# Chunked scan: the half of the rows that sends, stacked with both ranks into one product per level, against a zero-padded product per level and rank

**Profiler page.** How to read it: one execution, slowest core, us unless ns; L and a number is a source line. 1 busy time by engine, 2 the same in 40 slices (tenths; PEclk the granted TensorE clock), 3 DMA queues, 4 the chain that set the end, 5 groups by cost and what they waited for, 6 DMA issues and landing times. The chain is left out here.

```text
span 649.6 us, 8299 instructions
## 1 busy us (share of the span) xinstructions
PE 515.3 (79%) x2607; PEld 415.1 (64%) x2607; DVE 401.0 (62%) x961; ACT 237.8 (37%) x561; POOL 269.8 (42%) x273
## 2 busy tenths in 40 slices
PE   3966716999999999577899999949889976397750
PEld 2633315888888787455688888736679876297740
DVE  4539986989889998575443625076922335554537
ACT  2772600131221322235422343333047646144433
POOL 0005741678787777346233354031001001267743
PEclk9997857999999999868999999969969995599985
DMA  7000010000000000040000000060000010111222
GB/s 250 1 1 0 0 41 1 2 0 1 1 1 2 0 1 1 5 157 2 0 2 0 0 0 0 0 266 1 0 2 1 1 35 22 53 45 54 50 81 82
DMA packets 17430, 18.84 MB, mean 29 GB/s; under 512 B 4240, under 2 KB 14608, under 8 KB 17008
## 3 DMA queue, kind: packets, MB, share of 16 engines
q1 hardware_dynamic: 15920, 15.36, 7.2%
q0 software_dynamic: 1472, 3.02, 1.8%
HBM read 14.77 MB, written 3.60 MB: 28 GB/s over the span
## 5 line engine op out<-in xcount | busy, mean ns | idle before, releaser
L803 PE MATMUL terms_psum<-x_scaled,scores 128*128 128x256 f32 x512 | 115.9, 381 | 1.2 <-DVE terms L897 1.2
L803 PEld LDWEIGHTS terms_psum<-x_scaled,scores 128*128 128x128 f32 x512 | 95.6, 191 | 13.0 <-issue 1.4
L675 POOL TENSOR_TENSOR x_scaled<-x_heads,source_scale 128x512 f32<-128x512 f32 x62 | 66.9, 1109 | 9.0 <-PEq L138 9.0
L257 POOL TENSOR_TENSOR x_res<-x_res,layer_out 128x128 f32<-128x128 f32 x48 | 22.9, 506 | 108.4 <-ACT layer_out L250 108.1
L1053 PE MATMUL hidden_psum<-hidden_high,mlp_weights_high 128*128 128x512 f32 x128 | 51.9, 405 | 6.6 <-ACT gelu_out L1124 2.6
L1053 PE MATMUL hidden_psum<-hidden_low,mlp_weights_high 128*128 128x512 f32 x128 | 50.5, 395 | 0.0
L1053 PE MATMUL hidden_psum<-hidden_high,mlp_weights_low 128*128 128x512 f32 x128 | 50.4, 394 | 0.0
L870 DVE TENSOR_TENSOR terms<-terms_psum,target_scale 128x768 f32<-128x768 f32 (+1 forms) x32 | 34.7, 1085 | 19.0 <-PE terms_psum L808 19.0
L666 POOL TENSOR_TENSOR terms<-terms 128x768 f32<-128x768 f32 x15 | 27.2, 1816 | 45.4 <-DVE terms L870 45.4
L675 DVE TENSOR_TENSOR x_scaled<-x_heads,scale_psum 128x512 f32<-128x512 f32 x75 | 46.0, 679 | 0.0
L1850 ACT ACTIVATE expert_hidden<-slot_up_psum,slot_vecs 128x128 f32<-128x128 f32 x92 | 26.2, 368 | 45.1 <-PE slot_up_psum L1809 45.1
(11 more groups left out here) (297 smaller groups left out, 1201.9 us busy)
## 6 DMA issues: line engine op xcount, KB each, us to landing
expert_w<-in_ew1T SPq DMA_DIRECT2D x1, 2048.0 KB, 7.9
expert_w<-in_ew2T SPq DMA_DIRECT2D x1, 2048.0 KB, 13.2
x_res<-in_L_attn_x SPq DMA_DIRECT2D x4, 256.0 KB, 3.8
level_mask<-in_level_masks SPq DMA_DIRECT2D x1, 1024.0 KB, 10.3
mlp_late_weights<-in_h1T SPq DMA_DIRECT2D x1, 1024.0 KB, 5.5
mlp_late_weights<-in_h2T SPq DMA_DIRECT2D x1, 1024.0 KB, 8.9
rows<-payload SPq DMA_DIRECT2D x2, 512.0 KB, 3.2
layer_out<-routed SPq DMA_DIRECT2D x4, 256.0 KB, 3.7
```

The costliest lines, as they stand in the source:

```text
L257: self.nc.gpsimd.tensor_tensor(self.x[:, c, :], self.x[:, c, :], self.ao[:, c, :], ALU.add).then_inc(self.sem("x_added"), 1)
L675: return engine.tensor_tensor(heads(xs[:, k, level, :]), heads(p.xb[:, c, :]), e, ALU.mult)
L803: nc.tensor.matmul(p_terms[:, l, :], gm[:, k, j, r, :], xs[:, k, j, r * DI:(r + 1) * DI], start=(n == 0), stop=(n == len(parts) - 1))
```

**Starting point.**

- time, median of 3 runs: 652.27 us (650.86 to 652.97)
- profiled execution: 652.45 us, its span 649.6 us, granted clock 0.892
- busy in the span: PE 79%, DVE 62%, POOL 42%, ACT 37%
- terms on TensorE (line 803): first product at 106.3 us, last at 264.7 us
- 148 to 188 us: PE busy 40.00, DVE 35.28, POOL 31.30, ACT 8.76 us; clock 1.00; DMA share 0.00

**Computes.**

```python
sg = jnp.einsum('bclgn,bcmgrn->bclmgr', Cc, Bgc) * SCALE
sb = jnp.einsum('bclgn,bcmgrn->bclmgr', Cc, Bbc) * SCALE
dg = dmat.reshape(B, NC, L, L, G, E)      # exp(cum_l - cum_m) below the diagonal
y_intra = jnp.einsum('bclmgr,bclmge,bcmgerp->bclgep', sg, dg, xgc) + jnp.einsum('bclmgr,bclmge,bcmgerp->bclgep', sb, dg, xbc)
...
_, Sprev = jax.lax.scan(step, zeros, (cdec, st))
y_inter = SCALE * jnp.einsum('bclgn,bclge,bcgenp->bclgep', Cc, dec_in, Sprev)
y = (y_intra + y_inter).reshape(B, T, D_INNER)
y = _rms(y * jax.nn.silu(z))
return y @ W_out
```

**Patch.** Rows of x go to DRAM after the projection and come back, for each tile and level, in an order in which the 64 sending rows of r=0 and the 64 of r=1 fill the 128 partitions. The pair scores of a tile are copied to SBUF, stored to DRAM, and read back seven times in the same orders, so that one 128-deep product does a level. A row's own source keeps two products, with scores masked by the identity. The masks and source factors are laid out in the stacked order: for the factors TensorE applies selections (`stacked_columns`) that GpSimd prepares, and seven more products spread the weight w. Pair scores are made three tiles ahead instead of one.

```diff
@@ -312,10 +312,13 @@
             p.es = p.sb(m, "source_scale", [P, LEV + 2, NT, H])
             p.et = p.sb(m, "target_scale", [P, LEV, NT, H])
             p.cd = p.sb(m, "chunk_decay", [N, NT, H])
-            p.gmask = p.sb(m, "level_mask", [P, LEV + 1, R, P])
+            p.gmask = p.sb(m, "level_mask", [P, LEV, P])
+            p.x_kept = nc.dram_tensor("x_kept", (NT, R, P, DI), F32, kind="Internal").ap()
+            p.scores_kept = nc.dram_tensor("scores_kept", (NT, R, P, P), F32, kind="Internal").ap()
             with ExitStack() as m1:
                 p.rest = p.sb(m1, "proj_rest", [P, NT, REST])
                 p.tri = p.sb(m1, "triangles", [P, 2 * LEV, P])
+                p.stacked = p.sb(m1, "stacked_columns", [P, 2 * LEV, P])
                 p.vecs = p.sb(m1, "head_vecs", [P, 2, H])
                 p.nbias = p.sb(m1, "norm_bias", [P, R + 1, N])
                 p.rms = p.sb(m1, "rms", [P, NT, R + 1])
@@ -358,11 +361,18 @@
             p.load(sp, "w_in_in", w_in[:], i["L0_attn_W_in"])
 
             p.load(sp, "tri_in", p.tri[:], i["triangles"])
-            p.load(sp, "tri_in", p.gmask[:], i["level_masks"])
+            for level in range(LEV):
+                rows = i["level_masks"][:, level + 1, 0, :].rearrange("(a f s) t -> a f s t", f=2, s=1 << level)[:, 0, :, :]
+                for r in range(R):
+                    p.load(sp, "mask_in", p.gmask[r * P // R:(r + 1) * P // R, level, :], rows)
             p.load(sp, "vecs_in", p.vecs[:, 0, :], i["L0_attn_dt_bias"].unsqueeze(0).to_broadcast([P, H]))
             p.load(sp, "vecs_in", p.vecs[:, 1, :], i["L0_attn_A_log"].unsqueeze(0).to_broadcast([P, H]))
             for r, name in enumerate(["B", "B", "C"]):
                 p.load(sp, "nbias_in", p.nbias[:, r, :], i[f"L0_attn_{name}_norm_bias"].to_broadcast([P, N]))
+            for c in range(NT):
+                p.after(sp, "proj_out", c)
+                sp.dma_start(p.x_kept[c].rearrange("r s d -> s r d"),
+                             p.xb[:, c, :].rearrange("p (r d) -> p r d", r=R)).then_inc(p.sem("x_kept"), 16)
 
         @block.vector
         def _(v):
...
+            def stacked(n, columns, level):
+                halves = columns.rearrange("p (a f i) -> p a f i", f=2, i=1 << level)[:, :, 0, :]
+                dst = p.stacked[:, n, :].rearrange("p (r a i) -> p r a i", r=R, i=1 << level)
+                return nc.gpsimd.tensor_copy(dst, halves.unsqueeze(1).to_broadcast([P, R, P >> (level + 1), 1 << level]))
+
+            g.wait_ge(p.sem("const_in"), 16)
+            g.wait_ge(p.sem("tri_in"), 16)
+            for l in range(LEV):
+                stacked(l, p.shift if l == 0 else p.tri[:, LEV + l - 1, :], l)
+                ins = stacked(LEV + l, p.ident, l)
+            ins.then_inc(p.sem("columns_stacked"), 1)
 
 
 def decays(p):
@@ -482,12 +504,14 @@
         p_ang = p.ps(s, "angle_psum", [P, 512])
         p_next = p.ps(s, "next_psum", [P, 512])
         flat = lambda ap: ap.rearrange("p c h -> p (c h)")
+        w_bank = lambda k: banks[(2 * LEV + 2 + k) % 6] if k < 6 else p_ang
         block = s.enter_context(nc.Block())
 
 
 
         sums = [(p.et[:, l, :, :], tri[:, l, :]) for l in range(LEV)]
-        sums += [(p.es[:, l + 1, :, :], p.shift if l == 0 else tri[:, LEV + l - 1, :]) for l in range(LEV + 1)]
+        sums += [(p.es[:, l + 1, :, :], p.stacked[:, l, :]) for l in range(LEV)]
+        sums += [(p.es[:, LEV + 1, :, :], tri[:, 2 * LEV - 1, :])]
         sums += [(p.cd[:], p.ones[:, 0:N])]
...
+            nc.vector.tensor_tensor(flat(w), p_next[:], flat(p.es[:, 0, :, :]), ALU.add).then_inc(S("w_ready"), 1)
+            v.wait_ge(S("w_ready"), 1)
 
             def weighed(first, end):
                 for n in range(first, end):
                     v.wait_ge(S("exp_out"), n + 1)
-                    step(nc.vector.tensor_tensor(sums[n][0], sums[n][0], w, ALU.mult))
+                    if n == 2 * LEV:
+                        step(nc.vector.tensor_tensor(sums[n][0], sums[n][0], w, ALU.mult))
+                    else:
+                        v.wait_ge(S("w_spread"), n - LEV + 1)
+                        step(nc.vector.tensor_tensor(flat(sums[n][0]), flat(sums[n][0]), w_bank(n - LEV)[:], ALU.mult))
...
 
 
 
 BY_DVE = 5
-FIRST_BY_DVE = 7
+BY_POOL = LEV - BY_DVE
+EARLY = 3
 
 HALF_DONE = NT // 2 + 2
@@ -637,16 +673,21 @@
     nc = p.nc
     S = p.sem
     with ExitStack() as s:
-        bct = p.sb(s, "bc_turned", [N, 3, R + 1, P])
-        gm = p.sb(s, "scores", [P, 2, LEV + 1, R, P])
-        xs = p.sb(s, "x_scaled", [P, 2, LEV + 2, R * DI])
+        bct = p.sb(s, "bc_turned", [N, EARLY + 2, R + 1, P])
+        pairs = p.sb(s, "pair_scores", [P, 2, R, P])
+        own = p.sb(s, "own_scores", [P, EARLY + 1, R, P])
+        sources_in = p.sb(s, "level_scores_in", [P, 2, LEV, P])
+        gm = p.sb(s, "scores", [P, 2, LEV, P])
+        xk = p.sb(s, "x_levels", [P, 2, LEV, DI])
+        xs = p.sb(s, "x_scaled", [P, 2, LEV, DI])
+        x_own = p.sb(s, "x_own_scaled", [P, 2, R * DI])
+        x_end = p.sb(s, "x_end_scaled", [P, 2, R * DI])
         state = p.sb(s, "state", [N, 2, DI])
         decayed = p.sb(s, "state_decayed", [N, DI])
         tm = p.sb(s, "terms", [P, 2, LEV, DI])
         wo = p.sb(s, "w_out", [P, 2, D])
         ys = p.sb(s, "y_gated", [P, 2, DI])
-        yt = p.sb(s, "y_turned", [P, DI])
-        sq = p.sb(s, "y_squares", [P, DI])
+        yt, sq = (t[:].rearrange("p a d -> p (a d)") for t in (p.xt, p.xn))
         ss = p.eps_rows
         pt = p.ps(s, "bct_psum", [P, 512])
...
-            return engine.tensor_tensor(heads(xs[:, k, level, :]), heads(p.xb[:, c, :]), e, ALU.mult)
+            return engine.tensor_tensor(heads(dst), heads(p.xb[:, c, :]), e, ALU.mult)
+
+        def scale_levels(engine, k, lo, hi, e):
+            heads = lambda ap: ap.rearrange("p l (h q) -> p l h q", q=HD)
+            e = e.unsqueeze(3).to_broadcast([P, hi - lo, H, HD])
+            return engine.tensor_tensor(heads(xs[:, k, lo:hi, :]), heads(xk[:, k, lo:hi, :]), e, ALU.mult)
+
+        def stacked(rows, level):
+            return rows.rearrange("r s d -> (r s) d").rearrange("(a f i) d -> a f i d", f=2, i=1 << level)[:, 0, :, :]
+
 
         @block.sync
         def _(sp):
+
+            def x_in(c):
+                if c >= 2:
+                    p.after(sp, "b_scaled_dve", c - 2)
+                    p.after(sp, "b_scaled_pool", c - 2)
+                for level in range(LEV):
+                    p.load(sp, f"b_x_in{c % 2}", xk[:, c % 2, level, :], stacked(p.x_kept[c], level))
+
+            def pairs_out(c):
+                p.after(sp, "b_pairs", c)
+                p.load(sp, f"b_pairs_kept{c % 2}", p.scores_kept[c].rearrange("r s t -> s r t"), pairs[:, c % 2, :, :])
+
+            def scores_in(c):
+                sp.wait_ge(S(f"b_pairs_kept{c % 2}"), 16 * (c // 2 + 1))
+                if c >= 2:
+                    p.after(sp, "b_masked", c - 2)
+                for level in range(LEV):
+                    p.load(sp, f"b_scores_in{c % 2}", sources_in[:, c % 2, level, :], stacked(p.scores_kept[c], level))
+
+            sp.wait_ge(S("x_kept"), 16 * NT)
+            x_in(0)
+            pairs_out(0)
+            scores_in(0)
+            x_in(1)
+            pairs_out(1)
+            scores_in(1)
             for j, name in enumerate(["w1_s", "w2_s", "h1_s", "h2_s"]):
                 p.load(sp, "scales_in", p.scales[:, j, :], p.i[name])
...
+            for c in range(2, NT):
+                x_in(c)
+                pairs_out(c)
+                scores_in(c)
+
         @block.scalar
...
                     p.after(a, "b_gated", c - 2)
                 if c < NT - 1:
-                    nc.scalar.activation(scale_bank, p.es[:, LEV + 2 - BY_DVE:LEV + 2, c + 1, :], ACT.Copy)
+                    nc.scalar.activation(scale_bank, p.es[:, LEV + 1 - BY_DVE:LEV + 1, c + 1, :], ACT.Copy)
...
+                    a.wait_ge(S(f"b_pairs_kept{c % 2}"), 16 * (c // 2))
+                nc.scalar.activation(pairs[:, c % 2, :, :].rearrange("p r t -> p (r t)"), pg, ACT.Copy).then_inc(S("b_pairs"), 1)
+
+            for c in range(EARLY):
+                turned(c)
+                pairs_kept(c)
+            turned(EARLY)
             for c in range(NT):
+                if c < NT - EARLY:
+                    pairs_kept(c + EARLY)
                 scales_out(c)
                 if c >= 2:
                     y_out(c - 2)
-                if c < NT - 2:
-                    turned(c + 2)
+                if c < NT - EARLY - 1:
+                    turned(c + EARLY + 1)
 
                 if c == 3:
                     a.wait_ge(S("scales_in"), 64)
@@ -762,17 +857,21 @@
             def scores(c):
                 p.after(t, "b_turned_out", c)
 
-                p.after(t, "b_masked", c - 1)
-                p.after(t, "b_state", c - 1)
+                p.after(t, "b_own", c - 1)
+                if c >= EARLY:
+                    p.after(t, "b_state", c - EARLY)
```

(143 more changed lines are left out.)

**Forecast.** The DMA queue was to bound the scan at 9.2 us a tile: last mask 8 us earlier, last two tiles some 4 us faster, so 652.3 - 12 = 640 us. Predicted 641 us, range 627 to 660.

**Effect.** New time over old: 1.127, so slower.

The changed kernel took 734.03 us (730.21 to 736.38) against 651.57 us before: a ratio of 1.127, with a 95% interval of 1.120 to 1.133. The profiled execution has a span of 732.7 us against 649.6 us, 83.1 us more. By the timelines the scan ends (first statistics of its result, `x_row_stats`) at 349.7 us instead of 271.1 us, so 78.7 of the 83.1 us are in it or ahead of it. The other 4.4 us lie behind the scan (383.0 us from its end to the end of the kernel, against 378.5).

The account below looks back on a forecast made before the run.

Parts of the forecast that it names:

- The DMA queue becomes the pace of a tile, not the engines: In the scan, a chain of 15 transfers per tile from one queue sets the pace: gain 0.9 us a tile, not 2.6.
- 15 issues at 0.47 us and a landing of 2.1 us make 9.2 us a tile: Queue time of one scan tile: 15 x 0.47 + 2.1 = 9.2 us, against 10.1 before the change.
- The third mask near 121 us: Scan opening: first mask about 102 us, second at 111, third near 121, as the seven old loads stand between.
- By the engines alone a tile could take 7.5 us: Scan tile without the transfers: TensorE about 6.9 us, VectorE some 7, GpSimd about the same; 7.5 us possible.
- The last two tiles drain 4 us faster: End of the scan: the last two tiles were to drain some 4 us faster than before.
- The named way to slower: Scan: strided row transfers slower beside bulk traffic, 10.5 us a tile, 17 us more, 657 us; chance of slower 0.25.

**Why the prediction was wrong.**

The forecast was 641 us with 627 to 660; measured were 734.0 us, 82.5 more than before. Of the 93 us between forecast and measurement 71 lie in the 13 tiles behind the third mask, which took 14.7 us each instead of 9.2, and 21 in the opening ahead of it.

**The main cause: two of the 16 DMA engines carry most rows of the high levels, and the transfer that each tile waits for stands behind them.** The load of a level was written with its outermost dimension being the number of blocks, 2 at level 6 and 4 at level 5. Each tile brings its rows of x in by seven loads, one for each level, and the store of its pair scores is issued behind them. There the DMA share fell to 0.24 and then to 0.13 or 0.14, about what four and two engines make, for some 3 to 4 us, and the store of the pair scores landed after 6.4 us. With only the order of the rows within three of the seven x loads turned, so that the outermost dimension had 16 or more, and the same bytes and issues, the store landed after 2.4 us, a tile took 10.9 us instead of 14.7 and the kernel 671.9 us: 62 of the 82 us. (These rows then meet the factors of other rows, so the result of that run is not the kernel's; the work is the same.) With the level-6 load of x alone left out it took 697.6 us. The Trainium skill has the rule in "DMA: Bandwidth & Descriptors", section "Why a DMA increments its semaphore by 16 and not by 1", and these runs agree with it.

**"The DMA queue becomes the pace of a tile, not the engines": right.** SyncE's turn of two times seven issues, a store and a wait for its landing took 14.7 us, and before every mask from the second on VectorE stood idle until the scores were back. (The mask is VectorE's product of a tile's pair scores with the level masks.) With all transfers left out from the third tile on a tile took 8.1 us.

**"15 issues at 0.47 us and a landing of 2.1 us make 9.2 us a tile": this is the step that failed.** The issues took 4.1 + 0.5 + 4.0 us, 0.57 us each, with short gaps 8.7 us against 7.05: 1.6 us too few. The wait for the landing was about 6 us against 2.1, 4 us too few. The 2.1 us came from the load of `w_out`, 128 KB that stood in the queue with six other loads only and went to 128 partitions in one simple pattern. Neither held for a store right behind seven loads, three of them uneven. Over 13 tiles, 5.5 us each are 71 us.

**"The third mask near 121 us": 20.7 us too early, for the same reason in the main.** It started at 141.7 us; before the change it started at 116.8. The queue makes three turns ahead of it, and each took 14.4 to 14.5 us instead of the 9.2 of the forecast: 16 of the 20.7 us. A second limit stands close behind this one. The load of `w_out`, for which TensorE waits before its first tile, had moved from 91.9 us to 122.0 us, behind the transfers of two tiles, so that TensorE stood idle 24 us until 124.3 us. The prediction had counted the seven old loads only as issue time. This wait did not set the third mask of the changed kernel, ahead of which VectorE still stood idle 6.0 us for the scores. But with all transfers from the third tile on left out, the third mask started at 136.5 us, right behind VectorE's work on what TensorE had begun so late.

**"By the engines alone a tile could take 7.5 us": nearly, but sized on the wrong term.** Measured were 8.1 us. The mask over 896 elements was put at 1.0 us by its size, and this held where no GpSimd instruction was under way when it started (1.09 us). Its two inputs are now both in SBUF, while before one was in PSUM. With all transfers from the third tile on left out, and a GpSimd addition of 1.80 us started just ahead of it, it took 2.72 us, more than the 2.27 us of the old mask over 2,048 elements, which lasted so with GpSimd busy beside it. The Trainium skill says in "SBUF — State Buffer", section "SBUF: two separate sides", that VectorE with two SBUF inputs and GpSimd take turns on one port, each for a whole instruction. The rows agree with it in both directions: where the mask started first, it took 1.08 us and the GpSimd addition behind it 2.08 us instead of 1.27.

**"The last two tiles drain 4 us faster": right.** 17.1 us from the last mask to the end of the scan, 22.3 before.

**The named way to slower, strided row transfers that issue or land more slowly, was the right one,** but its price of 10.5 us a tile stood on no row. The issue alone would have given 10.8 (9.2 + 1.6). With the rows of x and of the scores dealt out evenly and the store issued ahead of the x loads, a tile took 9.5 us, close to the forecast, and the kernel 653.6 us, 1.005 (1.003 to 1.007) of the time before. The gain per tile (0.66 us by 13, 9 us, and 4 us at the end) is then spent on the opening, where the third mask still comes 11.4 us later. Two limits stand side by side there: TensorE stands idle 17 us, until `w_out` has landed at 117.1 us, and the queue issues the last of the third tile's scores only at 125.5 us. No run moved the old loads out of the opening.

So the change trades 3.2 us of TensorE a tile for 15 transfers, whose bare issuing takes 8.7 us or more of the 10.15 that a tile took. That leaves at most about 1.4 us a tile as long as one queue issues them all, and no run with these transfers was faster than the kernel before.

**What to carry to other kernels.**

When rows are reordered through DRAM, read the outermost dimension of each transfer's pattern before its bytes: if it is small, like the 2 and the 4 here, few engines carry the transfer, and what waits in the same queue waits for them. Turning the pattern so that the long dimension is outermost moves the same bytes; the rows then arrive in another order, and whatever meets them (here masks and factors) has to be laid out in it, which no run here did. Take the landing time of a transfer on which others wait from a row where it stands behind the same traffic, and count the issues of row patterns at what they take in the trace (here 0.57 us each, not 0.47), not only bytes. Before a load joins a queue's opening, look for older loads behind it that an engine waits for.

**What the runs showed of the hardware.**

- Issuing is not independent of the engines. Behind loads that two engines had to carry, the issue of one 128 KB store took 2.05 us, and 0.6 us once the rows were dealt out evenly. With the level-6 load first, seven issues took 5.2 us instead of 4.1. That a full queue of the busy engines holds the issuer back fits both, but was not tried by itself.
- Turning round the order of the uneven loads did not help (744.5 us against 734.0): with the two-engine load first the other engines stood idle at first (share 0.15), and the store landed after 6.1 us instead of 6.4.
- One VectorE instruction, 128x896 with both inputs in SBUF, took 1.09 us, or 2.72 us where a GpSimd instruction of 1.80 us had started just ahead of it. Where it started first, the GpSimd instruction was the one that took longer, 2.08 us instead of 1.27.
- While TensorE waited for the queue it stood idle 4 us a tile; the granted clock then fell to 0.50, its lower level of 1.2 GHz, and the score products took 441 ns instead of 272. The queue set the pace, so no cost of this shows in the time.
